# Cross-attention on eight cores: the last key tile goes into a run sum on GpSimd in place of a denominator product of its own

## The edit

Run 2 takes tile 12 as its fourth tile, added by a GpSimd instruction of 128x1024 elements; tile 12's denominator product goes, except in the last head, which keeps the order and the products of before. In GpSimd's queue the division moves from behind tile 5 to behind tile 6, and the low part from behind tile 9 to behind tile 8, ahead of tile 9's accumulating transfer.

```diff
-RUNS = ((1, 2, 5, 8), (3, 4, 6, 9), (7, 10, 11))
-SINGLES = (0, 12)
+RUNS = ((1, 2, 5, 8), (3, 4, 6, 9), (7, 10, 11, 12))
 BY_DMA = (5, 6, 8, 9)
-ADD_ORDER = ((0, 2), (1, 4), (0, 5), (1, 6), (0, 8), (1, 9), (2, 10), (2, 11))
+ADD_ORDER = ((0, 2), (1, 4), (0, 5), (1, 6), (0, 8), (1, 9), (2, 10), (2, 11), (2, 12))
...
+LAST_ALONE = (12,)
+LAST_RUNS = tuple(tuple(t for t in r if t not in LAST_ALONE) for r in RUNS)
+LAST_ADD_ORDER = ((0, 2), (1, 4), (0, 5), (1, 6), (0, 8), (1, 9), (2, 10), (2, 11))
+LAST_BLOCKS = ((None, 12), (1, None), (2, None))
...
-BLOCKS = {10: ((None, 0),), NT: ((0, None),), NT + 3: ((None, 12), (1, None), (2, None))}
+BLOCKS = {10: (None,), NT: (0,), NT + 3: (1, 2)}
...
-DIVIDE_BEHIND, LOW_BEHIND = 5, 9
+DIVIDE_BEHIND, LOW_BEHIND = 6, 8
...
             def add_tile(n, j, tile):
-                run = RUNS[j]
-                i = run.index(tile)
+                run = (LAST_RUNS if n == NKV - 1 else RUNS)[j]
+                i, rows = run.index(tile), rows_of(KEY_ORDER[tile])
...
-                    nc.gpsimd.tensor_tensor(run_sum[:, j, :], probs[:, run[0], :] if i == 1 else run_sum[:, j, :],
-                                            probs[:, tile, :], ALU.add).then_inc(added, 1)
+                    so_far = probs[:, run[0], :] if i == 1 else run_sum[:, j, :]
+                    nc.gpsimd.tensor_tensor(run_sum[0:rows, j, :], so_far[0:rows], probs[0:rows, tile, :],
+                                            ALU.add).then_inc(added, 1)
...
             for n in range(NKV):
-                for i, (j, tile) in enumerate(ADD_ORDER):
+                for i, (j, tile) in enumerate(LAST_ADD_ORDER if n == NKV - 1 else ADD_ORDER):
                     add_tile(n, j, tile)
...
                     if n >= 1 and tile == DIVIDE_BEHIND:
                         divide(n - 1)
                     if n >= 1 and tile == LOW_BEHIND:
                         attn_low(n - 1)
...
                 if n >= 1:
                     act.wait_ge(context_done, (n - 1) * NT + t + 1)
-                    if t in SUMMED:
+                    if t:
                         act.wait_ge(*summed(n - 1, t))
                     else:
-                        act.wait_ge(denom_done, (n - 1) * NB + SINGLE_BLOCK[t] + 1)
+                        act.wait_ge(denom_done, (n - 1) * NB + 1)
```

More of the change, by code:

```diff
@@ L82, in added_up_to @@
+LAST_RUNS = tuple(tuple(t for t in r if t not in LAST_ALONE) for r in RUNS)
+LAST_ADD_ORDER = ((0, 2), (1, 4), (0, 5), (1, 6), (0, 8), (1, 9), (2, 10), (2, 11))
+LAST_BLOCKS = ((None, 12), (1, None), (2, None))
+def added_up_to(tile, last):
+    runs, order = (LAST_RUNS, LAST_ADD_ORDER) if last else (RUNS, ADD_ORDER)
+    run = next(j for j, r in enumerate(runs) if tile in r)
+    if tile == runs[run][0]:
+        tile = runs[run][1]
     if tile in BY_DMA:
-        return "moved", run, 16 * (1 + sum(t in BY_DMA for r, t in ADD_ORDER[:ADD_ORDER.index((run, tile))] if r == run))
@@ L84, in added_up_to @@
-    return "added", run, 1 + sum(t not in BY_DMA for _, t in ADD_ORDER[:ADD_ORDER.index((run, tile))])
+        return "moved", run, 16 * (1 + sum(t in BY_DMA for r, t in order[:order.index((run, tile))] if r == run))
+    return "added", run, 1 + sum(t not in BY_DMA for _, t in order[:order.index((run, tile))])
 CONTEXTS = {5: (0, 1, 2), 8: (3, 4, 5, 6), 10: (7, 8), NT: (9, 10, 11), NT + 3: (12,)}
-BLOCKS = {10: ((None, 0),), NT: ((0, None),), NT + 3: ((None, 12), (1, None), (2, None))}
+BLOCKS = {10: (None,), NT: (0,), NT + 3: (1, 2)}
@@ L89 @@
 BATCH_SLOTS = {at % NT for at in (*CONTEXTS, *BLOCKS)}
-BLOCK_ORDER = [block for at in sorted(BLOCKS) for block in BLOCKS[at]]
-RUN_BLOCK = {run: i for i, (run, _) in enumerate(BLOCK_ORDER) if run is not None}
-SINGLE_BLOCK = {tile: i for i, (_, tile) in enumerate(BLOCK_ORDER) if tile is not None}
+BLOCK_ORDER = [run for at in sorted(BLOCKS) for run in BLOCKS[at]]
 NB = len(BLOCK_ORDER)
 assert [t for at in sorted(CONTEXTS) for t in CONTEXTS[at]] == list(range(NT))
-assert sorted([*SUMMED, *SINGLES]) == list(range(NT)) and sorted(SINGLE_BLOCK) == sorted(SINGLES)
@@ L96 @@
-assert sorted(RUN_BLOCK) == list(range(len(RUNS)))
+assert sorted(t for r in RUNS for t in r) == list(range(1, NT)) and sorted(BLOCK_ORDER[1:]) == list(range(len(RUNS)))
+assert sorted([*LAST_ALONE, *(t for r in LAST_RUNS for t in r)]) == list(range(1, NT))
 COPY_SLOT = 3
 RECIP_SLOTS = (4, 5, 6)
-DIVIDE_BEHIND, LOW_BEHIND = 5, 9
+DIVIDE_BEHIND, LOW_BEHIND = 6, 8
 HIGH_SLOT = 9
@@ L292, in summed @@
         def summed(n, tile):
-            how, run, count = added_up_to(tile)
+            how, run, count = added_up_to(tile, n == NKV - 1)
             if how == "moved":
@@ L440, in add_tile @@
             def add_tile(n, j, tile):
-                run = RUNS[j]
-                i = run.index(tile)
+                run = (LAST_RUNS if n == NKV - 1 else RUNS)[j]
+                i, rows = run.index(tile), rows_of(KEY_ORDER[tile])
                 if i == 1 and n >= 1:
-                    pool.wait_ge(denom_done, (n - 1) * NB + RUN_BLOCK[j] + 1)
+                    pool.wait_ge(denom_done, (n - 1) * NB + BLOCK_ORDER.index(j) + 1)
                 pool.wait_ge(exp_done, exps(n, tile))
@@ L463, in _ @@
             for n in range(NKV):
-                for i, (j, tile) in enumerate(ADD_ORDER):
+                for i, (j, tile) in enumerate(LAST_ADD_ORDER if n == NKV - 1 else ADD_ORDER):
                     add_tile(n, j, tile)
-                    if (n, i) == (0, 1):
+                    if (n, tile) == (0, 4):
                         add_values(NT - 1)
@@ L601, in copy_context @@
                 act.wait_ge(context_done, (n + 1) * NT)
-                act.wait_ge(denom_done, (n + 1) * NB)
+                act.wait_ge(denom_done, (n + 1) * NB + (n == NKV - 1))
                 if n >= 1:
@@ L977, in context_tile, with denominators @@
                 last.then_inc(context_done, 1)
-            def denominators(n, block):
-                run, tile = block
+            def denominators(n, run, tile=None, stop=False):
                 if run is None:
@@ L984, in denominators @@
                 else:
-                    pe.wait_ge(*summed(n, RUNS[run][-1]))
+                    pe.wait_ge(*summed(n, (LAST_RUNS if n == NKV - 1 else RUNS)[run][-1]))
                     source, rows = run_sum[:, run], P
@@ L989, in denominators @@
                                             source[0:rows, h * QN:(h + 1) * QN], start=False,
-                                            stop=block == BLOCK_ORDER[-1], skip_group_check=True)
+                                            stop=stop, skip_group_check=True)
                 last.then_inc(denom_done, 1)
@@ L995, in batch @@
                     context_tile(n, t)
-                for which in BLOCKS.get(at, ()):
-                    denominators(n, which)
+                for run in BLOCKS.get(at, ()):
+                    denominators(n, run, 0, stop=run == BLOCK_ORDER[-1])
             def o_product(u, k):
@@ L1050, in _ @@
                 context_tile(NKV - 1, t)
-            for which in BLOCKS[NT + 3][:-1]:
-                denominators(NKV - 1, which)
+            for run, tile in LAST_BLOCKS[:-1]:
+                denominators(NKV - 1, run, tile)
             for u in range(UN):
                 o_product(u, O_TILES)
-            denominators(NKV - 1, BLOCKS[NT + 3][-1])
+            denominators(NKV - 1, *LAST_BLOCKS[-1], stop=True)
             def o_lora(u):
```

## What the kernel has to compute

```python
def _lora_linear(x, W, A, B):
    return x @ W + 2.0 * (x @ A @ B)

q = _lora_linear(hidden_states, Wq, Aq, Bq)      # -> (b, 32, 512, 32)
k = _lora_linear(traces, Wk, Ak, Bk)             # -> (b, 8, 1601, 32), each repeated for 4 query heads
v = _lora_linear(traces, Wv, Av, Bv)
scores = jnp.einsum('bhqd,bhtd->bhqt', q, k) / jnp.sqrt(32)
attn = jax.nn.softmax(scores, axis=-1)
context = jnp.einsum('bhqt,bhtd->bhqd', attn, v)
out = hidden_states + _lora_linear(context, Wo, Ao, Bo)
```

## Where the time went without the edit

| What | Before |
|---|---|
| Median of three runs | 330.95 us (330.34 to 363.42) |
| The profiled execution's own time | 330.52 us |
| Its span, slowest core (all 8) | 328.7 us (327.0 to 328.7) |
| TensorE busy | 313.7 us, 95% |
| VectorE busy | 204.7 us, 62% |
| ScalarE busy | 189.8 us, 58% |
| GpSimd busy | 134.6 us, 41% |
| Granted TensorE clock, all cores | 0.995 to 1.0 |

### Profiler output for the unedited kernel

How to read it: one execution, slowest core, us unless ns; L and a number is a source line. 1 busy time by engine, 2 the same in 40 slices (tenths; PEclk the granted TensorE clock), 3 DMA queues, 4 the chain that set the end, 5 groups by cost and what they waited for, 6 DMA issues and landing times.

```text
span 328.7 us, 6047 instructions; the slowest of 8 cores (327.0 to 328.7 us)
## 1 busy us (share of the span) xinstructions
PE 313.7 (95%) x2404; PEld 231.2 (70%) x2404; DVE 204.7 (62%) x274; ACT 189.8 (58%) x368; POOL 134.6 (41%) x105
## 2 busy tenths in 40 slices
PE   3999979999999899999999999999999999999995
PEld 2899858999999777665665665666656555666674
DVE  2467796423839997767776676768767675540063
ACT  4464564542822038666776876857856777865610
POOL 2000310210410113575477387466466745746610
PEclk9999999999999999999999999999999999999999
DMA  6999626899475000593891991973995806936734
GB/s 151 307 271 321 198 65 163 289 228 262 162 151 140 0 0 2 109 191 83 158 195 28 174 204 37 191 158 64 177 240 124 162 0 128 198 126 115 143 100 158
DMA packets 22635, 49.07 MB, mean 149 GB/s; under 512 B 2768, under 2 KB 12496, under 8 KB 22608
## 3 DMA queue, kind: packets, MB, share of 16 engines
q1 hardware_dynamic: 18000, 31.92, 34.9%
q0 software_dynamic: 4608, 16.78, 27.7%
HBM read 23.82 MB, written 3.15 MB: 82 GB/s over the span
## 4 chain that ended last, share of the span: by engine, by line
PE 83%; ACT 4%; DVE 4%; DMA 4%; SPq 3%; issue 1%; ACTq 0%
PE first L947 17%; PE bank L960 15%; PE bank L974 15%; PE first L1007 7%; PE first L820 7%; PE bank L988 5%; PE bank L850 4%; PE bank L860 3%; PE first L860 3%; SPq L365 2%; DMA wq_raw<-in_wq 2%; DMA wo_raw_early<-in_wo 2%; ACT probs L596 2%; PE first L850 2%; PE bank L862 2%; PE first L862 1%
## 5 line engine op out<-in xcount | busy, mean ns | idle before, releaser
L714 DVE TENSOR_REDUCE part_max<-first 128x1 f32<-128x804 f32 x128 | 121.7, 987 | 34.0 <-PE first L947 32.6
L596 ACT ACTIVATE probs<-bank 128x512 f32<-128x512 f32 (+1 forms) x208 | 110.2, 599 | 45.8 <-PE bank L960 35.5
L947 PE MATMUL first<-k_stack,q_stack 96*128 96x402 f32 x256 | 74.0, 370 | 1.1 <-DVE part_max L714 0.9
L960 PE MATMUL bank<-q_stack,k_stack 128*128 128x512 f32 (+1 forms) x208 | 72.4, 412 | 2.3 <-ACT probs L596 2.3
L451 POOL TENSOR_TENSOR run_sum<-probs 128x1024 f32<-128x1024 f32 x24 | 59.6, 2485 | 32.9 <-ACT probs L596 32.9
L947 PEld LDWEIGHTS first<-k_stack,q_stack 96*128 96x128 f32 x256 | 42.1, 189 | 27.3 <-DVE part_max L714 15.7
L974 PE MATMUL bank<-probs,values 128*32 128x256 f32 (+1 forms) x832 | 53.2, 384 | 0.0
L960 PEld LDWEIGHTS bank<-q_stack,k_stack 128*128 128x128 f32 (+1 forms) x208 | 38.0, 185 | 15.8 <-ACT probs L596 10.9
L449 POOL DMA_DIRECT2D run_sum<-probs x32 | 27.7, 867 | 40.8 <-DMA run_sum<-probs 30.8
L974 PEld LDWEIGHTS bank<-probs,values 128*32 128x32 f32 (+1 forms) x832 | 23.0, 109 | 23.2 <-ACT probs L596 8.3
L418 POOL TENSOR_TENSOR values<-v_parts 128x256 f32<-128x256 f32 (+1 forms) x13 | 9.6, 743 | 64.0 <-ACT v_parts L535 64.0
(11 more groups left out here) (85 smaller groups left out, 330.7 us busy)
## 6 DMA issues: line engine op xcount, KB each, us to landing
run_sum<-probs POOLq DMA_DIRECT2D x32, 512.0 KB, 5.6
k_stack<-keys SPq DMA_DIRECT2D x24, 201.0 KB, 4.2
wq_raw<-in_wq SPq DMA_DIRECT2D x7, 512.0 KB, 7.5
ctx_raw<-in_ctxT SPq DMA_DIRECT2D x16, 192.0 KB, 7.3
q_stack<-q_scr SPq DMA_DIRECT2D x24, 128.0 KB, 4.4
wo_raw<-in_wo SPq DMA_DIRECT2D x5, 512.0 KB, 6.0
wq_raw<-in_wkv SPq DMA_DIRECT2D x8, 256.0 KB, 8.5
ctx_raw<-in_ctxT SPq DMA_DIRECT2D x16, 128.0 KB, 2.7
```

The lines of the kernel that those rows point to most:

```text
L596: nc.scalar.activation(probs[0:rows, t, h * BANK:(h + 1) * BANK], second[j % NSB][0:rows, :], ACT.Exp, scale=SCALE).then_inc(exp_done, 1)
L714: nc.vector.tensor_reduce(part_max[:, u, half:half + 1], first[:, 2 * half:2 * half + 2, 0:CH], AX.XY, ALU.max).then_inc(first_read, 1)
L947: last = nc.tensor.matmul(first[:, c, 0:CH], q_stack[n % NS][0:S3, u * P:(u + 1) * P], k_stack[n % NS][0:S3, c * CH:(c + 1) * CH], start=T ...
L960: nc.tensor.matmul(second[j % NSB][0:rows_of(kt), :], k_stack[n % NS][:, kt * P:kt * P + rows_of(kt)], q_stack[n % NS][:, h * BANK:(h + 1) ...
```

## Expected

The prediction took TensorE to bound the kernel where the change acts. From 330.6 us it took off 3.0 for the dropped products and added 0.5 for waits: 328.1 us, range 326.6 to 330.8.

## On the chip

New time over old: 0.9912, so faster.

The changed kernel takes 327.31 us (median of five runs, 326.60 to 328.31) against 330.34 us before, measured beside it. The ratio is 0.9912 with a 95% interval of 0.9884 to 0.9941: 0.9% faster, about 3 us.

What follows compares the result with a forecast made beforehand.

Steps and rivals of the forecast that it cites:

- What bounds: Inside attention TensorE is the limit, busy 22.66 of 23.00 us; work taken from its queue shortens a head one for one.
- The price of the product: Tile 12's denominator product on TensorE, eight matmuls, takes 0.43 us; dropping it in heads 0 to 6 saves 3.0 us.
- The add: GpSimd's add of tile 12, about 2.4 us a head, stays off the path; slack 1.0 us, next head about even.
- The moves: In GpSimd's queue the earlier low part delays tiles 10 to 12 up to 0.6 us, or brings them 0.6 us sooner.
- The sum: Whole kernel: undisturbed 330.6 us, less 3.0, plus 0.5, gives 328.1 us.
- the charge: Waits from the reordered GpSimd queue, put at 0.1 us a head and 0.5 us in all.
- The other side: GpSimd's adds end 1.4 us late in seven heads, costing 9.8 us: 337.5 us; slower by over 2% had chance 0.05.

## Afterwards

### Why the prediction was right, and which step of it failed

The main cause of the outcome is the denominator product that seven heads no longer run on TensorE. Put back alone, with the add and the queue order of the change kept, it took the kernel from 327.31 to 330.92 us, and seven heads from 162.6 to 165.6 us.

- **What bounds.** The prediction took TensorE for the limit inside attention (22.66 of 23.00 us busy at a granted clock of 1.00) and work taken from it as gained one for one. Right: a head became 0.44 us shorter, 23.25 to 22.81, and TensorE stayed as full.
- **The price of the product.** It took 0.43 us each, 3.0 us for seven. Measured: 2.9 us less over seven heads than before, 3.0 us by putting the product back. What could have misled is the mean of one matmul, about 380 ns: eight of them would make 3.0 us a head. The four heads' products go to four different groups of 32 columns, and the distance from the start of one group of eight to the next start in the queue was 0.43 us. The Trainium skill, in "TensorEngine Tiling (Array Packing)", Key Properties, says that such tiles operate independently and can execute their matmuls in parallel; the trace agrees, eight records of 379 ns in 0.43 us.
- **The add.** The prediction had it off the path, with 1.0 us of slack in one head and about none in the next. Right in kind: slacks of 1.5 us down to nothing, one short wait in the second head, where the head took 22.92 to 22.99 us in the eight cores and not 22.8. Head by head it did not hold: in the same core the head put at 1.0 us had 0.3 and the one put at none had 0.9, as tile 6's transfer took 6.8 us there instead of 5.6 in the first and 6.3 instead of 6.7 in the second. With product and add both left out the kernel took 327.29 us and the second head 22.81 us instead of 22.95, so the add cost about 0.1 us of the 3.
- **The moves: the step that failed.** The prediction said that in heads where tile 9's probabilities end the wait, as before the issue at 210.75, the low part ahead of tile 9's transfer would push everything behind it up to 0.6 us later, where the earlier transfer ends the wait it would bring it 0.6 us sooner, and it charged 0.5 us of waits in all. The wait of that head was read wrongly. These are ScalarE's line of the kernel before in that head, and what the source view says of tile 6's transfer, issued at 204.59:

```profile
208.51 1.09 ACT L596 ACTIVATE probs<-bank 128x512 f32<-128x512 f32 x2 [1.29 <-PE bank L960]
209.62 0.42 ACT L609 ACTIVATE attn_parts<-attn 128x256 fp32r<-128x256 f32 x1
```

```profile
L449 POOL DMA_DIRECT2D run_sum<-probs x1: 867/867/867, 204.6 to 204.6; - x1
...
DMA to landing us min/median/max: 5.6/5.6/5.6
```

Tile 9's exponentials were over at 209.60, and tile 6's transfer landed at about 210.2 (204.6 and 5.6), 0.55 us ahead of the issue. The head after it shows the same 0.55 us (227.87 and 6.7 make 234.57, issue at 235.13), and there the profile names the transfer. So the transfer ended both waits, and since ScalarE's high part follows tile 9's exponentials at once and ends at about 210.0, most or all of the low part fits into the wait. The moves were not a cost but a gain beside the add: with the queue order put back the kernel took 328.69 us and seven heads 1.0 us more, with TensorE waiting 0.18 to 0.36 us for the sum in the second head of every core. Both moves went back together in that run; by the traces it is the low part that counts, since its place set whether the first add began 0.61 or 1.25 us behind tile 9's issue, while tile 6's transfer was issued at the same point of a head with either order. Moved alone in the kernel before, they changed nothing (330.32 us).
- **The sum.** 330.6 less 3.0 plus 0.5 gave 328.1 us; the time was 327.31. The kernel before took 330.34 us, so 0.26 us of the difference is the starting point, and the rest is the charge of 0.5 us, of which the runs show about 0.1. The charge does not follow from its own rate either: 0.1 us a head makes 0.7 us in seven heads. The 3.0 us of the product make the result; the charge was the term of the wrong size.
- **The other side.** The strongest way to a slower kernel was put at 337.5 us (its terms give 337.4) by sums that come 1.4 us late in every head, for which no row was given. With the moves the latest cost its head about 0.15 us; even without them the waits took 1.0 us in all.

### What to carry to other kernels

Price an instruction on a saturated engine by the distance between starts in its queue, in the stretch where it stands; the recorded mean of overlapping column-tiled matmuls was seven times too large here. When work moves to an engine with room, compare the end of its last instruction with the start of the consumer, head by head: 2.4 us more of GpSimd's time was free in a head where it still ended 0.35 us ahead of its product, and the same work in another order cost 1.0 us over seven heads. Put what waits for something else into the wait that a transfer leaves, and check a named releaser against its own end time before building on it.

### What was not expected of the hardware

- Accumulating transfers of the same 512 KB from `probs` into a run sum landed after 4.5 to 7.0 us in the kernel before, and tile 9's issue followed about 0.55 us after the landing of tile 6's, in every head of every core. This spread, not the exponentials, set when tile 9's transfer could start, and so which heads had slack.
- The same add of 128x1024 on GpSimd took 2.37 to 2.38 us in most places and about 2.7 us for the first one behind tile 9's transfer, in every kernel measured; what stretches that one was not tried. In the seventh head the add of tile 11 took 3.20 us, beside a VectorE instruction with two operands in SBUF that was itself longer than the same one at 278.50, which no add ran beside. VectorE, then GpSimd, in the kernel before:

```profile
278.50 1.23 DVE L758 TENSOR_TENSOR wo_in_keys<-wo_raw,wo_in_keys 128x1024 fp32r<-128x1024 f32 x1 [3.26 <-ACT wo_in_keys L551]
282.89 3.72 DVE L758 TENSOR_TENSOR wo_in_keys<-wo_raw,wo_in_keys 128x1024 fp32r<-128x1024 f32 x1 [3.17 <-ACT wo_in_keys L551]
```

```profile
282.80 2.72 POOL L451 TENSOR_TENSOR run_sum<-probs 128x1024 f32<-128x1024 f32 x1
285.66 3.20 POOL L451 TENSOR_TENSOR run_sum<-run_sum,probs 128x1024 f32<-128x1024 f32 x1
```

- While VectorE works at maxima it was not slowed by a GpSimd that worked 2 us more in a head: the maxima of 128x804 took 987 ns each before and 986 after, over the whole kernel. The Trainium skill, in "GPSIMD Engine Reference", Key points, says that GpSimd shares its SBUF interfaces with VectorE and contends with instructions that have two SBUF inputs, or run in a two-port mode. Most of VectorE's busy time in a head is maxima over one PSUM operand, which is neither. The trace agrees on both sides, with no slowing beside the maxima and 3.72 us instead of 1.23 beside two SBUF operands, though no run separates this from other causes. It cost the change no time: in the seventh head of the changed kernel, where two adds took 3.2 us each, the sum was still ready 0.4 to 1.0 us ahead of its product.
